# The ends of two graph convolutions on VectorE and ScalarE, bias and relu in the next turning, second weights asked for early

### What does this kernel compute?

```python
def _gat_conv(x, src, dst, W, a_src, a_dst, b, heads, out_c):
    h = (x @ W).reshape(n, heads, out_c)
    s = jnp.einsum('nhc,hc->nh', h, a_src)
    d = jnp.einsum('nhc,hc->nh', h, a_dst)
    e = jax.nn.leaky_relu(s[src] + d[dst], NEG_SLOPE)
    e_max = jax.ops.segment_max(e, dst, num_segments=n)
    e = jnp.exp(e - e_max[dst])
    denom = jax.ops.segment_sum(e, dst, num_segments=n)
    alpha = e / (denom[dst] + 1e-16)
    out = jax.ops.segment_sum(h[src] * alpha[:, :, None], dst, num_segments=n)
    return out.reshape(n, heads * out_c) + b
...
    # src, dst with a loop at each node added
    h = _gat_conv(x, src, dst, W1, att_src1, att_dst1, b1, heads=8, out_c=32)
    h = jax.nn.relu(h)
    out = _gat_conv(h, src, dst, W2, att_src2, att_dst2, b2, heads=1, out_c=256)
...
x = x + _L0_gnn_ref(_layernorm(x, axis=-1), edge_index, ...)
# then a gated feed-forward with a small graph attention of its own (16 columns),
# a relation attention, and a layer of eight experts
```

### What does the change do?

The end of a convolution no longer uses GpSimd. With 8 heads (and in the 16-column attention) VectorE does all of it. With one head VectorE adds the bias to x while ScalarE scales the extra slots and the own rows tile by tile, and VectorE multiplies and adds the sums of each tile in one instruction. Bias and relu of the first convolution are applied by ScalarE's copy after the second turning. The second convolution's weights and the shift are loaded in the block of the first one's end, and bias_row of the second with the later loads.

```diff
@@ -1566,7 +1566,7 @@
 
 
 def turn_and_project(nc, c, name, x, xT, norm, normed=None, shift=None, loads=(), fold=None, projections=(),
-                     later_loads=(), load_beside=None):
+                     later_loads=(), load_beside=None, shape=ACT.Identity):
 
 
 
@@ -1741,7 +1741,7 @@
                         if shift is None:
                             nc.scalar.activation(out, psX[:, n % XB, 0:w * P], ACT.Copy).then_inc(copied, 1)
                         else:
-                            nc.scalar.activation(out, psX[:, n % XB, 0:w * P], ACT.Identity,
+                            nc.scalar.activation(out, psX[:, n % XB, 0:w * P], shape,
                                                  bias=shift[:, k:k + 1]).then_inc(copied, 1)
 
                 def emit(j, t, got):
@@ -2690,8 +2690,20 @@
                         turn_scores(k)
 
 
+class ConvolutionWeights:
+
+    def __init__(self, nc, s, name, W, att_src, att_dst, heads):
+        HC = W.shape[1]
+        self.weights = s.enter_context(nc.sbuf_tensor(f"{name}_weights", [P, KD, HC + 2 * heads], F32))
+        self.att = s.enter_context(nc.sbuf_tensor(f"{name}_att", [P, 2, HC], F32))
+        self.loads = [(self.weights[:, :, 0:HC], by_halves(W)),
+                      (self.att[:, 0, :], spread_row(att_src.rearrange("h c -> (h c)"))),
+                      (self.att[:, 1, :], spread_row(att_dst.rearrange("h c -> (h c)")))]
+
+
 def graph_attention(nc, c, g, name, x, norm, W, att_src, att_dst, bias, heads, scratch, out, h_rows, again=None,
-                    kept_xT=None, more_loads=(), beside=None, normed=None, aside=None, load_beside=None, marks=None):
+                    kept_xT=None, more_loads=(), beside=None, normed=None, aside=None, load_beside=None, marks=None,
+                    early=None, next_loads=(), shift=None):
 
 
 
@@ -2711,12 +2723,13 @@
         own = sb("own", [P, NT, H])
         rest = sb("rest", [P, NT, H])
         node_parts = sb("node_parts", [P, NT, PARTS, H], BF16)
-        bias_row = sb("bias_row", [P, HC])
+        bias_row = sb("bias_row", [P, HC]) if bias is not None else None
         tables = BlockTables(nc, s, g, name, H)
         table = scratch["table"][0:NP * (HC + H)].rearrange("(n w) -> n w", w=HC + H)
         with ExitStack() as w:
-            weights = w.enter_context(nc.sbuf_tensor(f"{name}_weights", [P, KD, HC + 2 * H], F32))
-            att = w.enter_context(nc.sbuf_tensor(f"{name}_att", [P, 2, HC], F32))
+            mine_w = early if early is not None else ConvolutionWeights(nc, w, name, W, att_src, att_dst, H)
+            weights, att = mine_w.weights, mine_w.att
+            late = [(bias_row[:, :], spread_row(bias))] if bias is not None else []
             prod = w.enter_context(nc.sbuf_tensor(f"{name}_prod", [P, 2 * KD, HC], F32))
             xT = kept_xT if kept_xT is not None else w.enter_context(nc.sbuf_tensor(f"{name}_xT", [P, KD, NP], F32))
 
@@ -2732,11 +2745,9 @@
                         prod[:, n, :].rearrange("p (h c) -> p h c", h=H), AX.X, ALU.add))
                 step.eng.wait_ge(step.sem, step.n)
 
-            turn_and_project(nc, c, f"{name}_h", x, xT, norm, normed=normed, loads=[
-                (weights[:, :, 0:HC], by_halves(W)),
-                (att[:, 0, :], spread_row(att_src.rearrange("h c -> (h c)"))),
-                (att[:, 1, :], spread_row(att_dst.rearrange("h c -> (h c)"))),
-                (bias_row[:, :], spread_row(bias))], later_loads=list(more_loads) + tables.loads(), fold=fold,
+            turn_and_project(nc, c, f"{name}_h", x, xT, norm, normed=normed,
+                loads=mine_w.loads if early is None else (), later_loads=late + list(more_loads) + tables.loads(), fold=fold,
+                shift=shift, shape=ACT.Relu,
                 load_beside=load_beside,
                 projections=[(weights, None, None, ((h_rows, 0, HC), (ends, HC, HC + 2 * H)), table)])
         split = sem("split")
@@ -2756,9 +2767,9 @@
         top = sb("top", [P, NT, H])
         recip = sb("recip", [P, NT, H])
         x_again = sb("x_again", [P, NT, D]) if again is not None else None
-        fin, pool_fin, shares, summed = sem("fin"), sem("pool_fin"), sem("shares"), sem("summed")
+        fin, shares = sem("fin"), sem("shares")
         exped, asked, back, blank = sem("exped"), sem("asked"), sem("back"), sem("blank")
-        SPLIT = NT if HC < P else 20
+        extras, owned, next_in = sem("extras"), sem("owned"), sem("next_in")
         sums = agg[:, :, 0:HC].rearrange("p t (h c) -> p t h c", h=H)
         mine = h_rows[:, :, 0:HC].rearrange("p t (h c) -> p t h c", h=H)
         top_flat, recip_flat, agg_flat = (t[:, :, :].rearrange("p t h -> p (t h)") for t in (top, recip, agg))
@@ -2766,16 +2777,36 @@
         def wide(a, t0, t1):
             return a[:, t0:t1, :].unsqueeze(3).broadcast_to([P, t1 - t0, H, C])
 
-        def scale_sums(ns, step, t0, t1):
-            step.mark(ns.tensor_tensor(sums[:, t0:t1], sums[:, t0:t1], wide(share, t0, t1), ALU.mult))
-
-        def scale_own(ns, step, t0, t1):
-            step.link(ns.tensor_tensor(mine[:, t0:t1], mine[:, t0:t1], wide(own, t0, t1), ALU.mult))
-            step.link(ns.tensor_tensor(h_rows[:, t0:t1, 0:HC], h_rows[:, t0:t1, 0:HC],
-                                       bias_row[:, :].unsqueeze(1).broadcast_to([P, t1 - t0, HC]), ALU.add))
-
-        def add_sums(ns, step, t0, t1):
-            step.link(ns.tensor_tensor(h_rows[:, t0:t1, 0:HC], h_rows[:, t0:t1, 0:HC], agg[:, t0:t1, 0:HC], ALU.add))
+        def add_extras(v, step, first):
+            rows_flat = x_again[:, :, :].rearrange("p t n -> p (t n)") if H == 1 else agg_flat
+            for n in range(EXTRA):
+                place = rows_flat[:, bass.ds(first[n] * (HC if H == 1 else AW), HC)]
+                if H == 1:
+                    v.wait_ge(extras, n + 1)
+                step.link(nc.vector.tensor_tensor(place, place, agg[:, NT + n, 0:HC], ALU.add))
+
+        def join_heads(v, step, first):
+            step.mark(nc.vector.tensor_tensor(sums[:, NT:g.slots], sums[:, NT:g.slots], wide(share, NT, g.slots), ALU.mult))
+            step.link(nc.vector.tensor_tensor(sums[:, 0:NT], sums[:, 0:NT], wide(share, 0, NT), ALU.mult))
+            step.mark(nc.vector.tensor_tensor(mine, mine, wide(own, 0, NT), ALU.mult))
+            add_extras(v, step, first)
+            step.link(nc.vector.tensor_tensor(h_rows[:, :, 0:HC], h_rows[:, :, 0:HC], agg[:, 0:NT, 0:HC], ALU.add))
+            if bias is not None:
+                step.link(nc.vector.tensor_tensor(h_rows[:, :, 0:HC], h_rows[:, :, 0:HC],
+                                                  bias_row[:, :].unsqueeze(1).broadcast_to([P, NT, HC]), ALU.add))
+                out(step, h_rows)
+
+        def join_rows(v, step, first):
+            v.wait_ge(back, 32)
+            step.link(nc.vector.tensor_tensor(x_again[:, :, :], x_again[:, :, :],
+                                              bias_row[:, :].unsqueeze(1).broadcast_to([P, NT, HC]), ALU.add))
+            add_extras(v, step, first)
+            for t in range(NT):
+                step.mark(nc.vector.scalar_tensor_tensor(x_again[:, t, :], agg[:, t, 0:HC], share[:, t, :], x_again[:, t, :],
+                                                         ALU.mult, ALU.add))
+            v.wait_ge(step.sem, step.n)
+            v.wait_ge(owned, NT)
+            step.link(nc.vector.tensor_tensor(h_rows[:, :, :], x_again[:, :, :], h_rows[:, :, :], ALU.add))
 
         with nc.Block() as block:
             @block.vector
@@ -2817,24 +2848,10 @@
                                                       recip_flat[:, bass.ds(first[n] * H, H)], ALU.mult))
                 v.wait_ge(fin, step.n)
                 v.sem_inc(shares, 1)
-                scale_sums(nc.vector, step, 0, SPLIT)
-                if HC < P:
-                    scale_sums(nc.vector, step, NT, g.slots)
-                scale_own(nc.vector, step, 0, SPLIT)
-                if HC >= P:
-                    v.wait_ge(pool_fin, 2)
-                for n in range(EXTRA):
-                    place = agg_flat[:, bass.ds(first[n] * AW, HC)]
-                    step.link(nc.vector.tensor_tensor(place, place, agg[:, NT + n, 0:HC], ALU.add))
-                v.sem_inc(summed, 1)
-                add_sums(nc.vector, step, 0, SPLIT)
-                if HC >= P:
-                    v.wait_ge(pool_fin, 5)
-                if again is not None:
-                    v.wait_ge(back, 32)
-                    out(step, h_rows, x_again)
+                if H == 1:
+                    join_rows(v, step, first)
                 else:
-                    out(step, h_rows)
+                    join_heads(v, step, first)
 
             @block.scalar
             def _(act):
@@ -2842,22 +2859,24 @@
                 for t in (share, own):
                     nc.scalar.activation(t[:, :, :], t[:, :, :], ACT.Exp).then_inc(exped, 1)
 
-            if HC >= P:
-                @block.gpsimd
```

(49 more changed lines are left out.)

### What did one profiled run look like?

How to read it: one execution, slowest core, us unless ns; L and a number is a source line. 1 busy time by engine, 2 the same in 40 slices (tenths; PEclk the granted TensorE clock), 3 DMA queues, 4 the chain that set the end, 5 groups by cost and what they waited for, 6 DMA issues and landing times. The chain is left out here.

```text
span 3688.5 us, 50047 instructions
## 1 busy us (share of the span) xinstructions
PE 2539.0 (69%) x11473; PEld 1624.8 (44%) x11474; DVE 2250.7 (61%) x6225; ACT 1262.8 (34%) x3246; POOL 1803.1 (49%) x1906
## 2 busy tenths in 40 slices
PE   0455566523565652589984888888847877999998
PEld 0333344322343431456663643333325656565556
DVE  5567777766676657334434668887878888233233
ACT  0233344313554551245542120000007974322323
POOL 1277777436777773277740057777726860000000
PEclk9777778766787886599996985555558998999999
DMA  2655555414444551312241159999956765000000
GB/s 78 132 149 154 158 156 158 79 29 135 129 134 105 145 123 41 84 30 34 47 52 51 28 186 353 355 354 354 355 142 182 226 184 157 1 0 0 0 0 35
DMA packets 377196, 471.58 MB, mean 128 GB/s; under 512 B 99152, under 2 KB 315494, under 8 KB 376894
## 3 DMA queue, kind: packets, MB, share of 16 engines
q0 software_dynamic: 82944, 223.79, 22.6%
q1 hardware_dynamic: 267640, 222.13, 20.0%
q10 hardware_dynamic: 26438, 23.66, 2.1%
HBM read 373.63 MB, written 95.79 MB: 127 GB/s over the span
## 5 line engine op out<-in xcount | busy, mean ns | idle before, releaser
L2514 POOL DMA_INDIRECT c_a_rows<-table,g_src_col x832 | 810.1, 974 | 352.9 <-issue 234.6
L2641 PE MATMUL c_a_psA<-c_a_rows,c_a_onehot 128*128 128x273 f32 (+1 forms) x1664 | 525.8, 453 | 98.8 <-ACT c_a_rows L2573 74.1
L1099 POOL DMA_INDIRECT r_a_rows<-table,r_a_slot x416 | 394.0, 947 | 128.2 <-issue 102.1
L2403 DVE TENSOR_TENSOR c_agg<-c_agg,c_a_psA 128x273 f32 (+1 forms) x832 | 355.5, 427 | 122.1 <-PE c_a_psA L2641 87.0
L2641 PEld LDWEIGHTS c_a_psA<-c_a_rows,c_a_onehot 128*128 128x128 f32 x1664 | 324.9, 216 | 222.6 <-ACT c_a_rows L2573 122.2
L1129 PE MATMUL r_a_psE<-r_query_parts,r_a_onehotT 128*128 x1248 | 341.8, 412 | 101.8 <-DVE r_store L1064 89.3
L2563 ACT ACTIVATE c_a_onehot<-iota,g_lane_col 128x128 f32<-128x128 f32 x832 | 265.6, 389 | 308.9 <-PE c_a_psA L2641 284.0
L2514 POOL DMA_INDIRECT t_a_rows<-table,g_src_col x288 | 272.7, 947 | 149.6 <-issue 84.1
L3577 DVE SCALAR_TENSOR_TENSOR xs<-l_e_psY,l_gate,xs 128x256 f32 (+1 forms) x200 | 83.5, 477 | 344.8 <-PE l_e_psY L3517 344.5
L3538 ACT ACTIVATE l_e_hidden<-l_e_psH,l_bias,l_scale 128x512 f32<-128x512 f32 (+1 forms) x224 | 162.8, 732 | 359.9 <-PE l_e_psH L3505 359.5
L1413 POOL TENSOR_TENSOR r_c_rows<-r_c_rows,r_store 128x256 f32<-128x256 f32 x312 | 200.9, 673 | 120.1 <-DMA r_c_rows<-spill 119.2
(11 more groups left out here) (605 smaller groups left out, 4596.2 us busy)
## 6 DMA issues: line engine op xcount, KB each, us to landing
spill<-r_a_rows SPq DMA_DIRECT2D x104, 512.0 KB
r_c_rows<-spill SPq DMA_DIRECT2D x104, 512.0 KB, 4.9
c_a_lanes<-g_lane_rows SPq DMA_DIRECT2D x104, 128.0 KB, 3.8
c_a_rows<-table,g_src_col POOLq DMA_INDIRECT x832
g_marks<-c_a_onehotT SPq DMA_DIRECT2D x104, 128.0 KB, 2.7
c_a_onehotT<-g_marks SPq DMA_DIRECT2D x104, 128.0 KB, 2.4
r_a_onehotT<-g_marks ACTq DMA_DIRECT2D x104, 128.0 KB
t_a_lanes<-g_lane_rows SPq DMA_DIRECT2D x72, 128.0 KB, 3.0
```

Of the source, the lines that this page charges most:

```text
L1099: nc.gpsimd.indirect_dma_start(out=rows[:, b, k, :], out_offset=None, in_=table[:, :], in_offset=bass.IndirectOffsetOnAxis(ap=slot[:, b, k ...
L2403: nc.vector.tensor_tensor(place, place, psA[:, n % BANKS, 0:RW], ALU.add).then_inc(added, 1)
L2514: nc.gpsimd.indirect_dma_start(out=rows[:, q % RQ, k, 0:width + H], out_offset=None, in_=table[:, :], in_offset=bass.IndirectOffsetOnAxis( ...
L2641: nc.tensor.matmul(psA[:, n % BANKS, 0:RW], onehot[:, q % RING, k, :], rows[:, q % RQ, k, :], start=True, stop=True).then_inc(summed, 1)
```

### What were the times without the change?

| what | before |
|---|---|
| median of three runs | 3695.17 us |
| profiled execution, its own time | 3690.35 us |
| its span | 3688.5 us |
| TensorE busy | 2539.0 us (69%) |
| VectorE busy | 2250.7 us (61%) |
| GpSimd busy | 1803.1 us (49%) |
| ScalarE busy | 1262.8 us (34%) |
| granted TensorE clock, mean | 0.795 |

### What did the forecast say?

VectorE plus GpSimd's interludes were taken to be alone on the path at both ends; savings of 15.9 + 5.5 - 1.5 + 21.0 = 40.9 us, perhaps 2 more from TensorE's clock, gave 3653 us, range 3644 to 3663.

### Did it help?

Change in run time: -1.3%.

The changed kernel took 3643.81 us, the median of four runs (3640.92 to 3654.86), against 3695.22 us before (3691.54 to 3695.78): 51.4 us less by the medians, whose quotient is 0.9861. The ratio estimated from all these runs is 0.9873, with a 95% interval of 0.9861 to 0.9885, which is 42.5 to 51.4 us. Timed again later it took 3645.31 us (3641.51 to 3651.8) against 3692.35 us: 47.0 us less, a ratio of 0.9875, interval 0.9858 to 0.9891, which is 40.2 to 52.4 us.

What follows compares the result with a forecast made beforehand.

Steps and rivals of the forecast that it cites:

- predicted sum of 40.9: Both convolution ends and the turning between: 15.9 + 5.5 - 1.5 + 21.0 = 40.9 us saved.
- VectorE and GpSimd took turns: Both convolution ends: one engine holds the other up, so the split buys nothing; 10.64 us against 5.49 for equal elements.
- First end: End of the first convolution: 30.7 us against 46.6, 15.9 us saved, with bias and relu on ScalarE's copies.
- Second turning: Turning after the first convolution: with weights already there, TensorE goes on at about 804.5 instead of 810.2; 5.5 us saved.
- table loads of Relu: Turning after the first convolution: 1.5 us taken back for table loads that Relu may ask for.
- up to 2 us for just that: Turning after the first convolution: perhaps 2 us more if TensorE reaches its higher clock sooner without its pause.
- Second end: End of the second convolution: 28.8 us after the change against 49.8 before, 21.0 us saved.
- fused multiply-add: End of the second convolution, VectorE: 25 of a tile at about 0.33 us each, 8.3 us.
- x, taken to have landed by the end of the shares: End of the second convolution: x has landed by 1437 us on the timeline of the kernel before.
- ScalarE's 37 scalings: End of the second convolution: 37 scalings at about 0.39 us, 14.4 us, ending earlier than VectorE's work.
- The feared loss: Second convolution's 580 us of gathers and matmuls take 8% longer, 46 us, giving about 3700 us; slower had chance 0.01.

Runs made afterwards that it cites:

- run 8: Not a follow-up run: part of "gathers and matmuls run 8% longer", where run is a verb; the forecast put this at 46 us.

### Why was the prediction right?

The prediction was 3653 us in a range of 3644 to 3663, faster with 0.97; measured were 3643.81 and, a second time, 3645.31 us, at the lower end of the range and the first 0.2 us below it. The direction and most of the size were right. The main cause is what it named: the ends of the two convolutions and the turning between them are on the path alone, and they became 41 us shorter (41.3 and 40.7 us in two traces of the changed kernel, against a predicted sum of 40.9). That the sums agree so closely is partly luck: the turning saved 2.6 us more than predicted, and the second end 2.4 us less. The medians fell by 47 to 51 us, 6 to 10 us more than the 41, and that part was not foreseen.

- **VectorE and GpSimd took turns.** It was read from the trace of before: a pass of 5120 elements took 5.49 us while GpSimd had to wait, and the next of the same size 10.64 us while GpSimd held it up. Shown: with GpSimd's part given to VectorE and nothing else changed, the kernel took 3680.2 us against 3692.35, every pass with two operands over 6400 elements took 6.82 or 6.83 us, and the ends were 5.6 and 5.4 us shorter. The Trainium skill, page "SBUF — State Buffer", section "Who interferes with whom", says that a VectorE instruction with two inputs in SBUF contends with a GpSimd instruction that reads SBUF. By that rule all these passes contend, and the trace agrees, with 10.64 us against 5.49. Of the 41 us about 11 come from this.
- **First end.** Predicted 15.9 us saved; measured 16.2 (46.6 to 30.4). Of them 5.6 are the split, and 10.4 the two passes for bias and relu, shown by putting them back: the first end grew from 30.4 to 40.8 us, and the turning was 35.2 us against 35.7 and 35.2 in the two traces of the changed kernel, so ScalarE's copy (0.69 us with bias and relu, 0.60 without) carries them for 0.5 us at most. By the medians putting them back cost 17.8 us; the other 7 aren't explained, beyond four runs that spread over 13 us.
- **Second turning.** Predicted 5.5 saved, less 1.5 for table loads of Relu: 4. Measured 6.6 (42.3 to 35.7). The mis-sized terms are these: no table load came at all (1.5), and while TensorE began its projections 5.7 us earlier, as predicted (3.4 us after the start and not 9.1), its first 16 matmuls of them also took 4.49 us instead of 5.72. Before, they came after a pause of 5.78 us, at a granted clock of 0.65; now they follow the transposes at once, at 0.81. The prediction had set aside up to 2 us for just that. With the weights asked for in the turning itself again, it was 40.1 us and the kernel 3651.87 us, against 3645.31.
- **Second end.** Predicted 21.0; measured 18.6 (49.8 to 31.2). The term that was mis-sized is the fused multiply-add: 9.99 us for 25 tiles, 0.40 us each, and not 0.33. The trace of the kernel before had a price for it, in the end of the relation attention, the same operation on 256 columns, 9.3 us for 22, 0.42 us each:

```profile
L3170 DVE SCALAR_TENSOR_TENSOR r_sums<-r_end_msgs,r_end_lone,r_sums 128x256 f32<-128x256 f32 x22 | 9.3, 481 | 0.2
```

And x, taken to have landed by the end of the shares, came 0.7 us after it. Of the 18.6 us the split has 5.4. The other 13 have no run of their own; the lines show what they are: the scaling of own rows (6.8 us) and of extra slots (3.3 us) left VectorE, and a scaling and an add of the sums (13.7 us) became the 9.99 us, less the 0.7 us of waiting. ScalarE's 37 scalings took 15.0 us beside VectorE, off the path, as predicted.
- **What was missing** is the rest of the gain. No trace shows it whole, and the runs hardly set it apart from chance: the 95% intervals of the two measurements are 42.5 to 51.4 and 40.2 to 52.4 us, and the kernel before had a median of 3695.22 us in its first four runs, 3692.35 in eleven later ones and 3691.15 in fifteen more. One part can be seen: in the turning after the second convolution, TensorE's clock stayed at 0.50 in the first trace of the changed kernel, 51.5 us, and reached 1.00 in the second, 44.7 us. The kernel before had the lower level in its one trace. Of all eight traces of the two kernels and their variants two had the higher level there, both with the second end changed. Where one trace of each kernel has 84 spare transposes ahead of that turning, both have the lower level, and the spans are 40.8 us apart; but without them the two traces at the lower level are only 35.5 us apart. A surplus from this stage's clock, drawn more often at the higher level after the change, would fit, but how often each kernel draws it was not measured, so it is not shown.
- **The feared loss did not come.** The prediction's strongest way to slower was a second convolution whose gathers and matmuls run 8% longer. They took 582.5 and 583.6 us in the two traces of the changed kernel, against 582.6 before.
- **Given back.** The end stage of the relation attention was 114.5 us before and 120.0 and 119.5 us in the two traces of the changed kernel, but 115.1 to 116.2 us in variants of it with the weights asked for in the turning again, with bias and relu back at the first end, or with the spare transposes, and 115.5 us with GpSimd's part given to VectorE alone. Its cause stays open; it works against the gain, not for it.

### What carries over to other kernels?

Where VectorE has passes with both operands in SBUF, a share given to GpSimd is paid for in turns: look for a pass that takes twice as long as its twin of equal size, and give the share back, or to ScalarE, whose 37 scalings ran beside VectorE here. A per-column bias and a relu ahead of a transposing copy cost next to nothing on that copy where TensorE sets the pace, and weights can be asked for one block before the one that uses them. Before pricing a new instruction, look whether the trace has the same operation and width elsewhere. Add up the stages of two traces before believing a difference of medians: here 41 us were the change's own, and in one stage 7 us hung on a clock level that one kernel draws either way.

### What did the runs show of the hardware that was not expected?

- The same stage of the same kernel, after the same 63 us of idle TensorE, ran at a granted clock of 0.50 throughout in one execution and at up to 1.00 in the next: 31.82 against 19.32 us of matmul time, 51.5 against 44.7 us of the stretch.
- 84 transposes in 11.2 us took TensorE towards the higher level (a mean granted clock of 0.86 from 1491 to 1498 us, and 1.00 in the last 2.4 us of them), but after a pause of 2.1 us and another of 1.0 us the following stage ran at the lower one for all its 30 us (granted 0.50 from 1504 to 1535 us), though it was busy for 29.85 of 31 us. In the changed kernel the same happened after one pause of 2.6 us. Work ahead of the stage did not secure its clock here.
- A chain of fused multiply-adds of 256 columns costs 0.40 us each (9.99 us for 25), while plain passes over all tiles cost 0.27 us for as many columns (6.82 / 25). In part that is the small instruction and not the fused form: a plain add of 256 columns in the same stage lasted 0.43 us, a fused one 0.48, and in the chain the fused ones overlap.
